# First loads in another order, row splitting earlier on GpSimd, row sums beside the squares, new instruction orders

## What was changed

The adjacency load waits for the first weights, and the bias rows come with one load instead of two, ahead of the columns. The column sums of the adjacency (a matmul and a copy to `brow`) move from `fuse_layer_1` and `copy_fused_1` to `sum_squares` and `norm_square`; `split_rows` moves ahead of all `rstd` in GpSimd's list. The first filling matmuls go from 9 to 7 and one is put ahead of `keys:0`. All four lists are ordered anew; only their heads are shown.

```diff
@@ -77,105 +77,105 @@
 TENSOR = """
-    first_fill:0 fuse:0 keys:0 sum_squares:0 fuse:1 values:0 squaring:0 scores:0 keys:1 values:1 squaring:1 scores:1
-    sum_diagonal:2 keys:2 squaring:2 squaring:3 turn_probs:0 squaring:4 fuse_layer_1:0 scores:2 sum_diagonal:5 mix:0
...
+    first_fill:0 fuse:0 keys:0 fuse:1 values:0 sum_squares:0 scores:0 keys:1 values:1 scores:1 squaring:0 squaring:1
+    keys:2 turn_probs:0 fuse_layer_1:0 sum_diagonal:2 scores:2 mix:0 squaring:2 turn_probs:1 keys:3 squaring:3
...
 SCALAR = """
-    copy_keys:0 copy_values:0 copy_keys:1 exps:0 exps:1 copy_keys:2 copy_values:1 copy_probT:0 copy_probT:1
...
+    copy_keys:0 copy_values:0 copy_keys:1 exps:0 copy_values:1 copy_keys:2 copy_probT:0 exps:1 exps:2 copy_probT:1
...
 VECTOR = """
-    idle:0 copy_fused:0 symmetric:0 masks:0 norm_square:0 copy_fused:1 first_power:0 add_rows:0 keep_square:0
-    biased:0 row_max:0 keep_square:1 add_diagonal:2 biased:1 invert_trace:2 row_max:1 keep_square:2 keep_square:3
-    keep_square:4 add_diagonal:5 invert:0 invert:1 copy_fused_1:0 biased:2 invert_trace:5 row_max:2 residual:0
...
+    idle:0 copy_fused:0 copy_fused:1 symmetric:0 masks:0 norm_square:0 add_rows:0 biased:0 row_max:0 first_power:0
+    keep_square:0 biased:1 keep_square:1 add_diagonal:2 invert:0 row_max:1 invert_trace:2 copy_fused_1:0 biased:2
+    row_max:2 keep_square:2 residual:0 keep_square:3 stats:0 moments:0 keep_square:4 add_diagonal:5 invert:1 eps:0
...
 GPSIMD = """
-    causal:0 constants:0 root:0 rstd:0 rstd:1 split_rows:0 rstd:2 rstd:3 rstd:4 rstd:5 rstd:6 rstd:7 t_rstd0:0
...
+    constants:0 causal:0 root:0 split_rows:0 rstd:0 rstd:1 rstd:2 rstd:3 rstd:4 rstd:5 rstd:6 rstd:7 t_rstd0:0
...
@@ -363,11 +363,10 @@
 
 
 def setup_scalar(act, a, t, s):
+    act.wait_ge(s["fuse_loaded"][0], 16)
     act.dma_start(t["adjs"][:, :, :], a["adjs"]).then_inc(s["adj_loaded"], 16)
+    act.dma_start(t["brow"][0:1, 0:6, :], a["brow"].rearrange("(a j) n -> a j n", a=1)).then_inc(s["rows_loaded"], 16)
     act.dma_start(t["cols"][:, :], a["cols"]).then_inc(s["rows_loaded"], 16)
-    brow = a["brow"].rearrange("(a j) n -> a j n", a=1)
-    act.dma_start(t["brow"][0:1, 0:5, :], brow[:, 0:5, :]).then_inc(s["rows_loaded"], 16)
-    act.dma_start(t["brow"][0:1, 6:7, :], brow[:, 5:6, :]).then_inc(s["rows_loaded"], 16)
 
 
 def setup_gpsimd(nc, pool, t, s):
@@ -396,12 +395,12 @@
     def split_rows(_):
 
         pool.wait_ge(s["sum_copied"], 1)
-        pool.wait_ge(s["rows_loaded"], 48)
-        nc.gpsimd.tensor_tensor(t["brow"][:, 2, :], t["brow"][:, 2, :], t["brow"][:, 6, :], ALU.add).then_inc(s["row_step"], 1)
+        pool.wait_ge(s["rows_loaded"], 32)
+        nc.gpsimd.tensor_tensor(t["brow"][:, 3, :], t["brow"][:, 3, :], t["brow"][:, 0, :], ALU.add).then_inc(s["row_step"], 1)
         pool.wait_ge(s["row_step"], 2)
-        nc.gpsimd.tensor_copy(t["bpart"][:, 0, :, :], t["brow"][:, 0:6, :]).then_inc(s["parts_ready"], 1)
+        nc.gpsimd.tensor_copy(t["bpart"][:, 0, :, :], t["brow"][:, 1:7, :]).then_inc(s["parts_ready"], 1)
         pool.wait_ge(s["parts_ready"], 1)
-        nc.gpsimd.tensor_tensor(t["bres"][:, :, :], t["brow"][:, 0:6, :], t["bpart"][:, 0, :, :], ALU.subtract).then_inc(s["row_step"], 1)
+        nc.gpsimd.tensor_tensor(t["bres"][:, :, :], t["brow"][:, 1:7, :], t["bpart"][:, 0, :, :], ALU.subtract).then_inc(s["row_step"], 1)
         pool.wait_ge(s["row_step"], 3)
         nc.gpsimd.tensor_copy(t["bpart"][:, 1, :, :], t["bres"][:, :, :]).then_inc(s["parts_ready"], 1)
         pool.wait_ge(s["parts_ready"], 2)
@@ -426,7 +425,7 @@
 
     def first_fill(_):
         pe.wait_ge(s["idle_ready"], 1)
-        fill(nc, t, b_G[0][:, :, :], 9)
+        fill(nc, t, b_G[0][:, :, :], 7)
 
     def fuse(j):
 
@@ -439,12 +438,12 @@
         pe.wait_ge(s["sums_ready"], 1)
         nc.tensor.matmul(b_eig[:, 2, 0:1], t["ones"][:, :], t["sums"][:, 0:1], start=True, stop=True) \
             .then_inc(s["squares_summed"], 1)
+        nc.tensor.matmul(b_eig[0:1, 3, :], t["ones"][:, 0:1], t["adjT"], start=True, stop=True).then_inc(s["squares_summed"], 1)
 
     def fuse_layer_1(_):
 
         pe.wait_ge(s["gat_loaded"], 16)
         pe.wait_ge(s["row_step"], 1)
-        nc.tensor.matmul(b_rows[0:1, 3, :], t["ones"][:, 0:1], t["adjT"], start=True, stop=True)
         for j in range(2):
             x = nc.tensor.matmul(b_rows[:, j, :], t["W1gT"], t["avec"][:, j, :], start=True, stop=True)
         x.then_inc(s["summed"], 1)
@@ -474,8 +473,9 @@
                                  t["sums"][:, 0:1]).then_inc(s["sums_ready"], 1)
 
     def norm_square(_):
-        dve.wait_ge(s["squares_summed"], 1)
+        dve.wait_ge(s["squares_summed"], 2)
         vec.tensor_scalar(t["stat"][:, 0:1], b_eig[:, 2, 0:1], 4e-30, None, ALU.add).then_inc(s["sums_ready"], 1)
+        vec.tensor_copy(t["brow"][0:1, 6, :], b_eig[0:1, 3, :]).then_inc(s["sum_copied"], 1)
 
     def first_power(_):
 
@@ -486,7 +486,7 @@
             .then_inc(s["eig"]["scaled"], 1)
 
     def add_rows(_):
-        dve.wait_ge(s["rows_loaded"], 48)
+        dve.wait_ge(s["rows_loaded"], 32)
         dve.wait_ge(s["ident_ready"], 3)
         vec.tensor_tensor(t["cols"][:, 0:16], t["cols"][:, 0:16], t["cols"][:, 20:36], ALU.add).then_inc(s["rows_ready"], 1)
         for j in range(2):
@@ -503,8 +503,7 @@
     def copy_fused_1(_):
         dve.wait_ge(s["summed"], 1)
         vec.tensor_copy(t["a1rep"][:, :], b_rows[:, 0, :])
-        vec.tensor_copy(t["a2rep"][:, :], b_rows[:, 1, :])
-        vec.tensor_copy(t["brow"][0:1, 5, :], b_rows[0:1, 3, :]).then_inc(s["sum_copied"], 1)
+        vec.tensor_copy(t["a2rep"][:, :], b_rows[:, 1, :]).then_inc(s["sum_copied"], 1)
 
     def scale_Wq(_):
         dve.wait_ge(s["late_loaded"], t["late"])
@@ -545,7 +544,7 @@
 
     def rayleigh_sums(_):
         pe.wait_ge(s["eig"]["diag"], normalised_before(SQUARINGS) + 1)
-        pe.wait_ge(s["rows_loaded"], 48)
+        pe.wait_ge(s["rows_loaded"], 32)
         pe.wait_ge(s["late_loaded"], t["late"])
         for j in range(2):
             nc.tensor.matmul(t["psum"][1][:, 2, j:j + 1], t["W1"][:, j * P:(j + 1) * P], t["cols"][:, 36:37], start=True, stop=True)
@@ -650,9 +649,11 @@
             pe.wait_ge(s["xT_copied"], a - NG + 1)
 
     def keys(a):
+        after(pe, s["key_copied"], a)
+        if a == 0:
+            fill(nc, t, b_val[:, :, :], 1)
         pe.wait_ge(load["G_ready"], 1 if a == 0 else 2)
         xT_there(a)
-        after(pe, s["key_copied"], a)
         nc.tensor.matmul(b_key[:, :, :], t["Gqk"][:, :], xT_of(t, a), start=True, stop=True).then_inc(s["key_done"], 1)
 
     def values(a):
@@ -674,7 +675,7 @@
         else:
 
             pe.wait_ge(load["masks_ready"], 1)
-            after(pe, load["sum_copied"], 1)
+            after(pe, load["sum_copied"], 2)
             pe.wait_ge(s["xT_copied"], a - NG + 1)
             nc.tensor.matmul(b_score[b][:, :, :], t["identb"][:, :], over(t["gat_mask"][:, :]), start=True, stop=True)
             nc.tensor.matmul(b_score[b][:, :, :], t["a2rep"][:, :], t["xT"][:, b], start=False, stop=True, skip_group_check=True)
@@ -692,7 +693,7 @@
 
     def mix(a):
         if a == 0:
-            pe.wait_ge(load["sum_copied"], 1)
+            pe.wait_ge(load["sum_copied"], 2)
         after(pe, s["probT_copied"], a + 1)
         after(pe, s["val_copied"], a + 1)
         after(pe, s["res_ready"], a)
@@ -1754,7 +1755,7 @@
         fuse=_np.stack([Wq.T, Wk.T, Wv.T, given["L0_gnn_Wo"]], axis=1),
         gat=_np.stack([given["L1_gnn_W"], given["L1_gnn_W"].T], axis=1),
         cols=_np.concatenate([as_columns(given[n]) for n in ("L2_gnn_bih", "L3_gnn_b1", "L1_gnn_a", "L2_gnn_bhh", "L3_gnn_be2")], axis=1),
-        brow=_np.stack([given[n] for n in ("L3_gnn_bc", "L3_gnn_bo", "L3_gnn_b2", "L2_gnn_bg0", "L2_gnn_bg1", "L3_gnn_be2")]),
+        brow=_np.stack([given[n] for n in ("L3_gnn_be2", "L3_gnn_bc", "L3_gnn_bo", "L3_gnn_b2", "L2_gnn_bg0", "L2_gnn_bg1")]),
```

More of the change, by code:

```diff
@@ L79 @@
 TENSOR = """
-    first_fill:0 fuse:0 keys:0 sum_squares:0 fuse:1 values:0 squaring:0 scores:0 keys:1 values:1 squaring:1 scores:1
-    sum_diagonal:2 keys:2 squaring:2 squaring:3 turn_probs:0 squaring:4 fuse_layer_1:0 scores:2 sum_diagonal:5 mix:0
-    squaring:5 turn_probs:1 values:2 mix:1 squaring:6 keys:3 squaring:7 values:3 scores:3 turn_probs:2
-    sum_diagonal:8 turn_x:4 squaring:8 mix:2 scores:4 squaring:9 turn_probs:3 squaring:10 values:4 turn_x:5
-    sum_diagonal:11 mix:3 squaring:11 turn_probs:4 scores:5 squaring:12 values:5 turn_x:6 mix:4 scores:6
@@ L85 @@
[L85 to L104, removed]
@@ L105 @@
-    m_up:1 m_down:0 m_down:1 m_turn:3 m_up:2 m_up:3 m_turn:4 m_down:2 m_turn:5 m_down:3 m_up:4 m_up:5 m_down:4
-    m_down:5 m_turn:6 m_turn:7 m_up:6 m_up:7 m_down:6 m_down:7
+    first_fill:0 fuse:0 keys:0 fuse:1 values:0 sum_squares:0 scores:0 keys:1 values:1 scores:1 squaring:0 squaring:1
```

(97 more changed lines are left out.)

29 lines of the change are left out of this document (8 added, 21 removed).

## What the kernel has to compute

```python
# layer 0: causal attention with adj added to the scores
scores = (x @ Wq) @ (x @ Wk).T / sqrt(C) + adj;  scores = where(causal, scores, NEG)
y = softmax(scores) @ (x @ Wv) @ Wo
# layer 1: graph attention
e = leaky_relu((Wh @ a1)[:, :, None] + (Wh @ a2)[:, None, :], 0.2), -inf where adj == 0
h = softmax(e) @ Wh
# layer 2: two GCN steps, then LSTMs over windows of 1 to 4 tokens
h = relu(adj @ (x @ Wg0 + bg0));  h = relu(adj @ (h @ Wg1 + bg1))
for p in 1..4: the last token of each window of p becomes lstm_p(window)
# layer 3: graph transformer
lam_max = eigvalsh(adj)[-1];  L_norm = 2 * adj / lam_max - I
x1 = relu(layernorm(L_norm @ x @ Wc + bc)) + x
x2 = layernorm(x1 + attention_4_heads(x1, adj) @ Wo + bo)
out = layernorm(x2 + gelu(x2 @ W1 + b1) @ W2 + b2)
```

## Baseline

| | |
|---|---|
| time, median of 3 runs | 249.34 us (249.16 to 250.38) |
| the profiled execution | 249.07 us, span of its slowest core 247.3 us |
| spans of cores 0 to 7 | 247.0, 243.0, 244.2, 244.0, 242.2, 244.0, 244.7, 247.3 us |
| mean granted clock of cores 0 to 7 | 0.965, 0.981, 0.974, 0.973, 0.981, 0.973, 0.971, 0.965 |
| TensorE (PE) matmul busy, core 7 | 215.5 us (87%) |
| VectorE (DVE), ScalarE (ACT), GpSimd (POOL) busy | 180.5 (73%), 168.7 (68%), 49.5 us (20%) |

### Profiler output for the unedited kernel

How to read it: one execution, slowest core, us unless ns; L and a number is a source line. 1 busy time by engine, 2 the same in 40 slices (tenths; PEclk the granted TensorE clock), 3 DMA queues, 4 the chain that set the end, 5 groups by cost and what they waited for, 6 DMA issues and landing times.

```text
span 247.3 us, 4807 instructions; the slowest of 8 cores (242.2 to 247.3 us)
## 1 busy us (share of the span) xinstructions
PE 215.5 (87%) x1468; PEld 167.4 (68%) x1468; DVE 180.5 (73%) x663; ACT 168.7 (68%) x460; POOL 49.5 (20%) x69
## 2 busy tenths in 40 slices
...
DMA packets 6861, 7.22 MB, mean 29 GB/s; under 512 B 1202, under 2 KB 5811, under 8 KB 6580
## 3 DMA queue, kind: packets, MB, share of 16 engines
...
## 4 chain that ended last, share of the span: by engine, by line
PE 50%; DVE 20%; ACT 16%; issue 7%; DMA 3%; POOL 2%; POOLq 0%; ACTq 0%; DVEq 0%; SPq 0%
PE bank L1068 8%; ACT raw L1320 7%; PE bank L1043 4%; PE bank L1021 3%; PE bank L1023 3%; PE bank L1022 3%; DMA x<-in_xT_dram 3%; PE bank L664 3%; PE bank L540 3%; DVE mlp_st L294 2%; PE bank L700 2%; ACT gate L1085 2%; PE bank L421 2%; ACT res L1356 2%; DVE val L1607 2%
## 5 line engine op out<-in xcount | busy, mean ns | idle before, releaser
L1085 ACT ACTIVATE gate<-bank,cols 128x512 f32<-128x512 f32 (+2 forms) x78 | 40.5, 561 | 10.6 <-PE bank L1068 8.7
L1490 POOL TENSOR_TENSOR tr_rstd<-tr_var,half 128x4 f32<-128x4 f32 x12 | 12.7, 1062 | 116.3 <-DVE tr_var L309 116.3
L1068 PE MATMUL bank<-state,raw 128*128 128x256 f32 (+2 forms) x96 | 28.4, 439 | 0.1
L1021 PE MATMUL bank<-token_high,W_high 128*128 128x256 f32 (+2 forms) x60 | 22.6, 377 | 1.1 <-ACT gate L1085 1.1
L1320 ACT ACTIVATE raw<-bank,tr_top 128x128 f32<-128x128 f32 x64 | 22.5, 407 | 0.0
L1068 PEld LDWEIGHTS bank<-state,raw 128*128 128x128 f32 x96 | 17.5, 189 | 6.7 <-issue 2.9
L1022 PE MATMUL bank<-token_high,W_low 128*128 128x256 f32 (+2 forms) x60 | 19.7, 328 | 0.0
L1023 PE MATMUL bank<-token_low,W_high 128*128 128x256 f32 (+2 forms) x60 | 19.6, 327 | 0.0
L832 POOL TENSOR_TENSOR rstd<-var,half 128x4 f32<-128x4 f32 x8 | 8.1, 1016 | 44.7 <-DVE var L309 44.7
L1099 ACT ACTIVATE gate<-cell 128x512 f32<-128x512 f32 (+2 forms) x22 | 11.1, 511 | 7.6 <-DVE cell L1132 6.3
L1320 ACT ACTIVATION_READ_ACCUMULATOR raw<-bank,tr_top 128x1 f32 x64 | 15.9, 248 | 0.0
...
## 6 DMA issues: line engine op xcount, KB each, us to landing
...
bg<-bpart SPq DMA_DIRECT2D x9, 0.5 KB, 1.7
```

The lines of the kernel that those rows point to most:

```text
L1021: nc.tensor.matmul(bank(t, k, b, g), t["W_high"][:, q, g, :], high, start=True, stop=False)
L1068: nc.tensor.matmul(bank(t, k, b, g), t["raw"][:, 1, q * GATES + g, :], view(L["state"], k, b), start=False, stop=True) \
L1085: nc.scalar.activation(view(L["gate"][g], k, b), bank(t, k, b, g), ACT.Tanh if g == G else ACT.Sigmoid, bias=t["cols"][:, q * GATES + g:q ...
L1490: nc.gpsimd.tensor_tensor(rs[:, :], var[:, :], t["half"][:, :], ALU.pow).then_inc(s["norms"][n]["rstd_ready"], 1)
```

## Expected

The slowest cores, 0 and 7, were taken to set the end, a nearly always busy TensorE carrying their late start through. 249.3 - 2.4 (head) - 1.5 (splitting) = 245.4 us, range 242.6 to 248.3.

## Measured

Run time went down by 0.5%.

Over 20 runs of each kernel the changed one took 248.69 us and the kernel before 250.05 us (medians); the ratio is 0.995, with a 95% interval of 0.9934 to 0.9965. By the ratio the change gives 1.25 us, and the time lies just above the range given. The ratio and the spans leave out one execution of the changed kernel, 276.4 us, in which four cores ran at a lower clock.

A forecast was written before the change was run, and what follows sets the result against it.

The forecast's parts named there:

- The splitting: GpSimd's row splitting moved to the head, beside fewer VectorE normalising instructions: counted as 1.5 us gained on every core.
- The earlier x: Head: slow cores' wait for x shrinks to about 1.6 us; 3.3 us gained with clock up, 0.6 without, weighted 2.4.
- just in time: Head: the adjacency, loaded later and due near 9 us, still arrives in time for the squares.
- The new lists: New orders of the later stages: counted as zero, within 1.5 us either way.

## Looking back

### Why the gain was a third of what was predicted

The direction was right, the size was not: 3.9 us were predicted and 1.25 us measured.

**Main cause.** The whole net gain comes from one part, the bias rows' splitting moved ahead on GpSimd. With only this part and what it needs (the row sums made earlier, one load of the bias rows instead of two) in the kernel before, the ratio to the kernel before was 0.9937 (0.9911 to 0.9962), 1.6 us; the complete change had 0.995 (0.9934 to 0.9965), 1.25 us. All the rest, the new load order, the fills and the new lists, added nothing to it that can be told from zero, where 2.4 us had been counted.

**The splitting: right.** Counted at 1.5 us, it gave 1.6. Before, two normalising instructions of VectorE took 2.58 us instead of 0.59 beside it, and TensorE stood for 1.9 us. With the splitting moved alone this wait was gone. On cores 0 and 7, late in both kernels, with the same clock in the same stretches, the way from the first projection (the first matmuls on x) to the end fell from 239.4 us to 237.8 and 237.9 us. A part was not foreseen: behind the old wait four of the eight cores ran at 1.2 GHz for a while (granted clock 0.50 on core 5 at 34 to 36 us), and took 73.6 or 73.7 us from the first scores to the first LSTM product where two with the clock up took 72.0. But the two slowest cores of that execution were not among the four, so the 1.6 us do not rest on it. Part of the gain is paid back, since GpSimd stretches VectorE in the head, the first 15 us, instead (one such wait of TensorE was 1.28 us). The Trainium skill (SBUF — State Buffer, "Who interferes with whom") says that VectorE and GpSimd take a shared pair of SBUF ports as an exclusive lock, held for a whole instruction, so that the other blocks. The trace agrees in kind: two VectorE instructions from SBUF to SBUF took 2.58 us instead of 0.59 beside two of GpSimd that took 0.81 and 1.63 us, while in the changed kernel a VectorE addition that takes its first input from PSUM kept its 0.68 us beside a GpSimd subtraction of 1.63 us.

**The earlier x: the step that failed.** The prediction said that the wait of the slow cores for x shrinks to about 1.6 us, that with two chances in three the clock then stays up, and that the slow cores so come to where the median core is, 3.3 us less, weighted to 2.4 us. The waits did shrink, and the clock did not stay up. In the changed kernel three cores waited 1.72, 1.77 and 2.10 us for x, and on all three the next groups of matmuls ran at 1.2 GHz (on one of them, the slowest core, the projection already did): first values, first scores and second projection took about 2.05, 2.08 and 1.91 us instead of 1.13, 1.16 and 1.02, 2.7 us in all. With the first loads alone put back in their old order the ratio was 0.9976 (0.9949 to 1.0004), so the new load order was worth 0.6 us at that, and as the intervals overlap it may have been worth nothing.

The transfer did come earlier as reckoned: in four profiled executions with the new loads and fills the first projection began at 6.2 us on average over 32 cores, against 6.7 over the 8 cores of the kernel that has the same lists and fills and the old loads. But the first scores began at 11.2 us with the new loads and at 10.9 with the old ones: on the average core the lead was gone. Two more things were left out of the sum, and they held the cores that had x early. The adjacency, held back behind the weights, came so late that TensorE waited 0.7 to 1.9 us for the sums of squares on three of eight cores; "just in time" was wrong there. The columns, now last, held VectorE for up to 1.6 us, and behind a wait of 1.83 us for the stretched first power one of these cores lost its clock: it took 74.1 us from the first scores to the first LSTM product instead of 71.1, and ended second slowest. A third was in the fills: two fewer at the start left TensorE at 1.2 GHz when x came, and the projection took up to 2.05 us; with nine it took 1.49 at most, and the ratio was 0.9926 (0.9897 to 0.9955). What the load order seems to have done is to narrow the spread: over the runs the slowest core took 247.7 us with the old order and 246.8 with the new, the quickest 242.6 and 243.0, and the slowest core sets the time.

**The new lists: counted as zero, worth about 1 us the wrong way.** The kernel with new lists and old loads (0.9976) and the one with old lists, old loads and the early splitting (0.9937) differ by 1.0 us. That is not sharply known, as their intervals overlap a little and they also differ in the fills. The traces place the loss behind the first LSTM state product: from there to the end 162.0 to 163.1 us against 161.2 to 161.5. Ahead of it there is none, 74.3 to 77.8 us from the first projection against 74.6 to 76.9. In the LSTM TensorE waited 2.6 us for the gates instead of 1.1. With the old order put back only behind the last eigenvalue operation nothing was gained in time (0.9967, 0.9946 to 0.9987), and the stretch took 161.8 to 162.1 us. So the larger part lies ahead of that operation, where the last squarings are laid between the LSTM's matmuls. Which of the swaps does it was not tried.

**The sum as measured:** 1.6 (splitting) + 0.6 (load order) - 1.0 (lists, with the fills) = 1.2 us. It comes out by construction, since the last two terms are differences of the same ratios, and is no check of them. Only the first term was measured by itself, with an interval clear of zero.

**The range** had its upper end, 248.3 us, only 1.0 us below the 249.3 us of the three runs of the kernel before then known; over 20 runs that kernel took 250.05 us. These 0.7 us are why a gain of 1.25 us still ended above the range. They are no part of the failed step: of the 2.65 us by which the gain fell short, 1.8 us are the head's by the sum above, and 1.0 us the lists'. Nor was one execution enough to tell the odds: it had two late cores and six quick ones, and another with the same loads and fills (only the splitting moved) had its first scores at 12.5 us or later on six cores.
